# Attention rows in another order on Trainium2: scores up to two rows ahead, row maximum in parts, mask added by VectorE, and other load orders

**Trace summary.** The page is one execution under the profiler, slowest core; times in us unless marked ns, Lnnn a source line. Parts: engine busy times, 40 slices in busy tenths (PEclk is TensorE's granted clock), DMA queues, the critical chain, the costliest instruction groups (busy, mean ns, idle before and its releaser), DMA issues.

```text
span 3899.3 us, 57577 instructions; the slowest of 8 cores (3889.6 to 3899.3 us)
## 1 busy us (share of the span) xinstructions
PE 3466.0 (89%) x18080; PEld 1639.1 (42%) x18080; DVE 1963.9 (50%) x3382; ACT 1391.9 (36%) x2088; POOL 282.5 (7%) x516
## 2 busy tenths in 40 slices
PE   5999999999999999999958778887887787878799
PEld 3444444444444444444424344444444443444344
DVE  5577655555555555555524444434343444444243
ACT  5312333333333333333224343443434343434332
POOL 1000000000000000000000000000000000000011
PEclk9889999999999999999979999999999999999999
DMA  7334333333333333333552323232652323232797
GB/s 245 113 119 130 111 110 110 109 110 110 109 109 109 111 112 111 111 111 112 163 203 93 108 92 117 97 110 98 203 175 101 105 95 111 90 103 93 240 309 247
DMA packets 132869, 508.29 MB, mean 130 GB/s; under 512 B 19584, under 2 KB 19600, under 8 KB 122336
## 3 DMA queue, kind: packets, MB, share of 16 engines
q1 hardware_dynamic: 102528, 415.28, 34.0%
q0 software_dynamic: 30048, 89.33, 6.5%
HBM read 416.46 MB, written 88.08 MB: 129 GB/s over the span
## 4 chain that ended last, share of the span: by engine, by line
PE 77%; ACT 9%; issue 6%; DVE 5%; DMA 2%; DVEq 1%; ACTq 0%; SPq 0%; POOL 0%; POOLq 0%
PE psum L904 46%; PE psum L976 12%; ACT E_r L800 8%; PE psum L996 6%; PE psum L938 5%; PE psum L925 3%; PE psum L949 3%; DVE dg L677 2%; DVE mx L669 1%; PE psum L863 1%; DVE rl L674 1%; DMA sti<-dw 1%; DMA stf<-wv 1%; DMA YT<-y_scr 1%; ACT ET L809 0%
## 5 line engine op out<-in xcount | busy, mean ns | idle before, releaser
L904 PE MATMUL psum<-T,wS 128*128 128x512 f16 x3552 | 800.3, 382 | 0.0
L809 ACT CAST ET<-psum 128x512 f16<-128x512 f32 (+3 forms) x640 | 334.2, 522 | 918.5 <-PE psum L938 918.3
L976 PE MATMUL psum<-hE,Wd 128*128 128x512 bf16 x2048 | 571.5, 382 | 20.5 <-ACT dst L785 20.2
L976 PE MATMUL psum<-hO,Wd 128*128 128x512 bf16 x2048 | 569.7, 381 | 20.3 <-DMA hO<-h_scr 20.3
L669 DVE TENSOR_REDUCE mx<-psum 128x1 f32<-128x128 f32 (+15 forms) x256 | 330.6, 1291 | 439.1 <-PE psum L927 439.1
L904 PE MATMUL psum<-B,wA 128*128 128x512 f16 x2368 | 542.1, 382 | 0.0
L904 PEld LDWEIGHTS psum<-T,wS 128*128 128x128 f16 x3552 | 349.8, 98 | 426.4 <-issue 31.2
L938 PE MATMUL psum<-dg,E_r 128*128 128x128 f16 x2176 | 225.2, 218 | 322.2 <-DVE dg L677 317.7
L938 PEld LDWEIGHTS psum<-dg,E_r 128*128 128x128 f16 x2176 | 146.3, 97 | 571.5 <-issue 526.3
L904 PEld LDWEIGHTS psum<-B,wA 128*128 128x128 f16 x2368 | 233.3, 99 | 284.5 <-issue 22.1
L773 ACT ACTIVATE sil<-C_r,gs_c 128x512 bf16<-128x512 f32 x256 | 184.6, 722 | 438.1 <-DVE C_r L628 172.9
(11 more groups left out here) (87 smaller groups left out, 3134.7 us busy)
## 6 DMA issues: line engine op xcount, KB each, us to landing
sti<-dw SPq DMA_DIRECT2D x256, 512.0 KB, 3.2
sti<-gw SPq DMA_DIRECT2D x128, 512.0 KB, 5.2
sti<-uw SPq DMA_DIRECT2D x128, 512.0 KB, 4.6
h_scr<-h_r POOLq DMA_DIRECT2D x256, 128.0 KB, 2.0
stf<-wqk SPq DMA_DIRECT2D x40, 512.0 KB, 4.6
x_r<-x SPq DMA_DIRECT2D x16, 1024.0 KB, 8.0
hE<-h_scr SPq DMA_DIRECT2D x16, 1024.0 KB, 11.3
hO<-h_scr SPq DMA_DIRECT2D x16, 1024.0 KB, 17.0
```

What stands on the lines that cost most here:

```text
L809: e.copy(ET[r.unit % 2][:].rearrange("p (b h q) -> p b h q", b=16, h=2) [:, 4 * c:4 * c + nbk, r.h, :], bank(4, 0, 128 * nbk).rearrange("p ...
L904: mm = e.matmul(bank(pbank(n, pi, g)), w[LEFT[pi]][:, k * 128:(k + 1) * 128], RIGHT[pi][:, g * 4096 + k * 512:g * 4096 + k * 512 + 512], s ...
L976: mm = e.matmul(bank(6 + b), Wd[p % 4][:, (k % 8) * 128:(k % 8) * 128 + 128], hb[b][:, k * 512:(k + 1) * 512], start=(k == 0), stop=(k == 63))
```

**Starting point.**

| what | value |
|---|---|
| time, median of 3 runs | 3913.41 us (3913.34 to 3915.81) |
| the profiled execution | 3900.83 us, span of its slowest core 3899.3 us |
| mean granted TensorE clock, by core | 0.980 to 0.982 |
| TensorE matmuls busy | 3466.0 us, 89% of the span |
| VectorE, ScalarE busy | 1963.9 us (50%), 1391.9 us (36%) |
| TensorE busy from 195 to 2020 us (products) | 1775.12 of 1825 us |
| TensorE busy from 2730 to 3000 us (down and attention) | 216.80 of 270 us |
| TensorE busy from 3640 to 3700 us (change to the last stage) | 44.67 of 60 us |
| DMA from 0 to 97.5 us (input stage) | 245 GB/s, busy share 0.79 |

**Reference program.**

```python
xn = _layernorm(x)                                  # x: (8, 2048, 2048), one 2048 x 2048 a core
Q, K, V = xn @ Wq.T, xn @ Wk.T, xn @ Wv.T           # 16 query heads, 4 key/value heads, head size 128
Q, K = apply_rope(Q), apply_rope(K)
scores = einsum('bkgtd,bksd->bkgts', Q, K) / sqrt(128)
attn = softmax(where(causal, scores, finfo.min))
s = einsum('bkgts,bksd->bkgtd', attn, V) @ Wp.T
h = silu(xn @ Wg.T) * (xn @ Wu.T)                   # Wg, Wu: 8192 x 2048, (int32 - 128) * scale of the row
g = silu(h @ Wd.T)                                  # Wd: 2048 x 8192, likewise
out = x + s * g
```

**Modification.**

`attention_schedule` puts the scores of a row one or two rows ahead of its turns: two where the row and the two before it have at most 8 blocks (two such rows lie in separate halves of four PSUM banks), one otherwise. The exponential of the next row goes behind the copy of the first turn (two rows ahead) or of the last turn but one, and the turns of rows with two and more turns stand at other ticks. The mask is no longer a matmul with an identity into PSUM, but an addition by VectorE in PSUM. The maximum is taken for each 512 columns as their scores are done, then over the parts, negated in the same operation; the factor 1/sqrt(128) moves from maximum and exponential into the cast of the Wq pieces. In the input stage x is loaded ahead of the Wv pieces, which move to another queue and a later place in ScalarE's order, the values lag five tiles instead of three, and the sums over x (T1 to T4) are spread over several tiles. At the change to the down stage K is loaded earlier and the h pieces of both halves in another order; at the change to the last stage YT is loaded a quarter of the tokens at a time.

```diff
+def scores_after(k):
+
+    if k < 2:
+        return -1
+    return k - 2 if max(ROWS[k].nb, ROWS[k - 1].nb, ROWS[k - 2].nb) <= 8 else k - 1
+
+
 def attention_schedule():
     span = (0, 5, 7, 9, 11)
-    base, acc = [], 4.0
+    turn_at = ((), (0,), (0, 3), (0, 2, 5), (0, 2, 4, 7))
+    base, acc = [], 6.0
     for r in ROWS:
         base.append(int(acc))
         acc += 0.985 * span[r.nc]
@@ -79,28 +87,28 @@
     def put(table, tick, item):
         table.setdefault(tick, []).append(item)
 
-    put(pe, 0, ("S", 0, 0))
-    put(dve, 0, ("MX", 0, 0))
+    for k in range(2):
+        put(pe, 0, ("S", k, 0))
+        put(dve, 0, ("MX", k, 0))
     put(act, 0, ("EX", 0, 0))
-    put(dve, 3, ("DG", 0, 0))
     for r in ROWS:
         n, b = r.n, base[r.n]
-        put(pe, b, ("T", n, 0))
-        put(act, b, ("ET", n, 0))
-        if n + 1 < 256:
-            put(pe, b + 1, ("S", n + 1, 0))
-            put(dve, b + 1, ("MX", n + 1, 0))
+        put(dve, b - 1, ("DG", n, 0))
+        for c in range(r.nc):
+            put(pe, b + turn_at[r.nc][c], ("T", n, c))
+            if c == 0:
+                for k in (n + 1, n + 2):
+                    if 2 <= k < 256 and scores_after(k) == n:
+                        put(pe, b, ("S", k, 0))
+                        put(dve, b, ("MX", k, 0))
+            put(act, b + turn_at[r.nc][c], ("ET", n, c))
+            if n + 1 < 256:
+                early = scores_after(n + 1) < n
+                if c == (0 if early else max(0, r.nc - 2)):
+                    put(act, b + turn_at[r.nc][c], ("EX", n + 1, 0))
         if r.h == 0 and n > 0:
-            put(pe, b + 2, ("PV", r.unit - 1, 0))
-            put(dve, b + 3, ("Y", r.unit - 1, 0))
-        last = b + 1
-        for c in range(1, r.nc):
-            put(pe, b + 2 * c + 1, ("T", n, c))
-            put(act, b + 2 * c + 1, ("ET", n, c))
-            last = b + 2 * c + 1
-        if n + 1 < 256:
-            put(act, last, ("EX", n + 1, 0))
-            put(dve, base[n + 1] - 1, ("DG", n + 1, 0))
+            put(pe, b + 2 + r.nc // 3, ("PV", r.unit - 1, 0))
+            put(dve, b + 3 + r.nc // 3, ("Y", r.unit - 1, 0))
...
 
-        for tt in range(4):
+        for tt in range(10):
             load_x(tt)
-        for q in range(4):
+        for q in range(VP, VP + 4):
             load_piece(q)
-        for q in range(4, VP):
-            load_piece(q)
-        for tt in range(4, NT):
+        for tt in range(10, NT):
             load_x(tt)
-        for q in range(VP, DP0):
+        for q in range(VP + 4, VP + 4 * (NQK + 3)):
             load_piece(q)
 
         def load_k(kv):
             if kv >= 2:
-                e.wait_ge(pe_s, 64 * (kv - 1))
+                e.wait_ge(pe_s, T_FIRST[64 * (kv - 1)])
             else:
                 e.wait_ge(o_st, 64 * NQK)
                 ge(e, c12_d, 2 * NG if kv else 0)
                 ge(e, h_d, 8 * NJ if kv else 0)
             e.dma_start(Kb[kv % 2][:], qk_scr[kv]).then_inc(k_in[kv % 2], 16)
+
+        load_k(0)
+        for q in range(VP + 4 * (NQK + 3), DP0):
+            load_piece(q)
...
         for q in range(DP0, DP0 + 4):
             load_piece(q)
-        load_k(0)
-        load_h(0, 0, 0)
-        load_h(0, 0, 1)
         load_q(0)
-        load_h(0, 0, 2)
+        for pc in range(6):
+            load_h(0, 0, pc)
         load_v(0)
-        for pc in range(3, 8):
-            load_h(0, 0, pc)
         load_h(0, 1, 0)
         load_h(0, 1, 1)
         load_q(1)
+        load_h(0, 1, 2)
+        load_h(0, 1, 3)
+        load_h(0, 1, 4)
+        load_h(0, 1, 5)
+        for q in range(DP0 + 4, DP0 + 8):
+            load_piece(q)
+        load_h(0, 0, 6)
+        load_h(0, 1, 6)
+        load_h(0, 0, 7)
+        load_h(0, 1, 7)
         load_q(2)
-        for pc in range(2, 8):
-            load_h(0, 1, pc)
         load_q(3)
         load_k(1)
         load_v(1)
-        for p in range(4, DPN):
+        for p in range(8, DPN):
...
-        def load_yt(hd):
+        def load_yt0(hd):
             e.wait_ge(pe_dn, 248 + hd // 2 + 1)
             for i in range(2):
                 e.wait_ge(y_st[i], 32 * 2 * (hd // 2 + 1))
-            e.dma_start(YT[:, hd * T:(hd + 1) * T], y_scr[hd]).then_inc(yt_in[hd], 16)
+            e.dma_start(YT[:, hd * T:hd * T + 512], y_scr[hd][:, 0:512]).then_inc(yt_in[hd], 16)
+
+        def load_yt(ch):
+            e.dma_start(YT[:].rearrange("p (h t) -> p h t", h=16)[:, :, ch * 512:(ch + 1) * 512],
+                        y_scr[:, :, ch * 512:(ch + 1) * 512].rearrange("h p t -> p h t")).then_inc(ytc_in[ch], 16)
 
         def load_d(oc):
             if oc < 2:
@@ -423,11 +439,14 @@
             e.dma_start(xT[oc % 2][:], xt_d[oc * 128:(oc + 1) * 128, :]).then_inc(xT_in[oc % 2], 16)
 
         for hd in range(16):
-            load_yt(hd)
+            load_yt0(hd)
+        load_d(0)
+        load_yt(1)
         load_xt(0)
-        load_d(0)
+        load_yt(2)
+        load_yt(3)
+        load_d(1)
         load_xt(1)
...
     def gpsimd_program(e):
-        e.dma_start(idh[:], idh_d).then_inc(const_in, 16)
-        e.dma_start(idb[:], idb_d).then_inc(const_in, 16)
+        e.dma_start(idh[:], idh_d).then_inc(idh_in, 16)
+        e.wait_ge(x_in[2], 16)
+        for q in range(VP):
+            if q >= 4:
+                e.wait_ge(cast_a, q - 3)
+            e.dma_start(st_f[q % 4][:], wv_d[q]).then_inc(wv_in[q % 4], 16)
...
+        wide = 0
         for t in range(NTICK + 8):
             if t % 8 == 2 and t // 8 + 3 >= 4:
                 down_cast(t // 8 + 3)
@@ -664,11 +695,24 @@
                 if kind == "MX":
                     r = ROWS[k]
                     w0 = r.bank * 512
-                    e.wait_ge(pe_s, k + 1)
                     ge(e, ex_a, k - 1)
-                    e.tensor_reduce(mx[k % 2][:], psum[:, w0:w0 + 128 * r.nb], AX, OP.max).then_inc(mx_d, 1)
-                    e.wait_ge(mx_d, k + 1)
-                    e.tensor_scalar(nm[k % 2][:], mx[k % 2][:], -SC, None, OP.mult).then_inc(nm_d, 1)
+                    for c in range(r.nc - 1):
+                        e.wait_ge(pe_s, T_FIRST[k] + c + 1)
+                        e.tensor_reduce(mxp[k % 2][:, c:c + 1], psum[:, w0 + 512 * c:w0 + 512 * c + 512],
+                                        AX, OP.max).then_inc(mx_d, 1)
+                    wide += r.nc - 1
+                    diag = psum[:, w0 + 128 * r.nb - 128:w0 + 128 * r.nb]
+                    e.wait_ge(pe_s, T_FIRST[k] + r.nc)
+                    e.tensor_tensor(diag, diag, neg[:], OP.add).then_inc(mk_d, 1)
+                    e.wait_ge(mk_d, k + 1)
+                    tail = psum[:, w0 + 512 * (r.nc - 1):w0 + 128 * r.nb]
+                    if r.nc == 1:
+                        e.tensor_reduce(nm[k % 2][:], tail, AX, OP.max, negate=True).then_inc(nm_d, 1)
+                        continue
+                    e.tensor_reduce(mxp[k % 2][:, r.nc - 1:r.nc], tail, AX, OP.max).then_inc(mx_d, 1)
+                    wide += 1
+                    e.wait_ge(mx_d, wide)
+                    e.tensor_reduce(nm[k % 2][:], mxp[k % 2][:, 0:r.nc], AX, OP.max, negate=True).then_inc(nm_d, 1)
...
-            if n < NQK:
+            if n < 2:
                 e.copy(dstw[:], st_f[q % 4][:]).then_inc(cast_a, 1)
+            elif n < NQK:
+                e.activation(dstw[:], st_f[q % 4][:], AF.Identity, scale=SC).then_inc(cast_a, 1)
             else:
...
-            if tt < 4:
-                cast_v(2 * tt)
-                cast_v(2 * tt + 1)
-            if tt >= 4:
-                v_evac(tt - 4)
+            if 2 <= tt < 6:
+                cast_v(2 * tt - 4)
+                cast_v(2 * tt - 3)
+            if tt >= 7:
+                v_evac(tt - 7)
         tp_evac(NT - 1)
         for i in range(4):
             cast_piece(0, i)
-        for tt in range(NT - 4, NT):
+        for tt in range(NT - 7, NT):
             v_evac(tt)
...
-                    e.activation(E_r[k % 2][:, 0:128 * r.nb], psum[:, w0:w0 + 128 * r.nb], AF.Exp, scale=SC,
+                    e.activation(E_r[k % 2][:, 0:128 * r.nb], psum[:, w0:w0 + 128 * r.nb], AF.Exp,
                                  bias=nm[k % 2][:], accum_out=lsum[k % 2][:]).then_inc(ex_a, 1)
...
             transposes(tt)
-            if tt >= 3:
-                values(tt - 3)
-        for tt in range(NT - 3, NT):
+            if tt >= 5:
+                values(tt - 5)
+        for tt in range(NT - 5, NT):
             values(tt)
...
             for c in range(r.nc):
                 hi = min(cols, 512 * c + 512)
-                last = c == r.nc - 1
                 e.matmul(psum[:, w0 + 512 * c:w0 + hi], q, Kb[r.kv % 2][:, 512 * c:hi],
-                         start=True, stop=not last)
-            e.matmul(psum[:, w0 + cols - 128:w0 + cols], idb[:], neg[:],
-                     start=False, stop=True).then_inc(pe_s, 1)
+                         start=True, stop=True).then_inc(pe_s, 1)
```

(66 more changed lines are left out.)

**Outcome.** Faster: a run takes 6.7% less time than it did.

| what | before | after |
|---|---|---|
| runs that the ratio compares | 3913 to 3916 us | 3652.32 and 3655.73 us |
| ratio of these runs, 95% interval | | 0.9335 (0.9308 to 0.9362) |
| median of all four runs each | 3914.61 us | 3684.21 us |
| profiled execution, span of its slowest core | 3900.83, 3899.3 us | 3712.69, 3711.2 us |
| VectorE instructions | 3382 | 3958 |

The ratio makes the change 260 us faster than 3914 us. It leaves out two of the four runs of the changed kernel, the profiled one (3712.69 us) and one of 3968.44 us, which had a lower granted clock on some or all cores and took longer, and one of the four of the kernel before (4068.13 us). In the profile of the changed kernel the mean granted TensorE clock was 0.959 to 0.966, where the kernel before had 0.980 to 0.982; the products took 1861 us on the slowest core, against 1811.

What follows compares the result with a forecast made beforehand. The prediction took TensorE as the bound, held up in attention by each row's series before the next diagonal. Its sum was 3913 - 180 (waits) - 17 (mask) - 16 (stage changes) - 3 (input) = 3697, said as 3700 us, range 3640 to 3780.

Steps and rivals of the forecast that it cites:

- The bound and the mechanism: Attention stage: one row's series makes TensorE wait 291.7 us; short rows wait for the maximum, the longest for ScalarE's queue.
- What would remain: Attention stage: 110 us of diagonal waits stay, 10 to 20% for rows up to 8 blocks, perhaps half for longer ones.
- The size of the gain: Whole kernel: from 3913 us to 3697 us, stated as 3700 us.
- the 180 us put on the waits: Attention stage, 2020 to 3640 us: TensorE's 291.7 us of diagonal waits shrink to 110 us, a gain of 180 us.
- The mask off TensorE, 17 us gained: Attention stage: 247 mask matmuls go, each costing nearer 0.07 than the 0.22 us shown, 17 us in all.
- the way to a slower kernel: Attention rows: VectorE's small operations and copies behind the exponential make 1.5 us waits a row, 3971 us; chance of slower 0.04.
- The maximum in parts: Attention stage, longer rows: the maximum runs beside the scores but costs a little more than its 2.29 us.
- Stage changes, 16 us gained: Changes to down and last stage: waits for hO (20.3 us) and YT (20.95 us) shrink, by 8 us each.
- The 20.95 us taken for YT: Change to the last stage: counted as waiting for YT, of which 8 us would be gained.
- The input stage, 3 us: Input stage: bound by its loads, the change there gives 3 us.

**Why the prediction came out as it did.**

The main cause of the 260 us is that TensorE no longer waits for the diagonal of the next row as before: 317.7 us in 237 waits became 106.0 us in 140. The largest single part of it is one move in ScalarE's order, the exponential of the next row ahead of the copy of the last turn. Made alone in the old kernel it gained 100 us; taken back alone in the new one it lengthened the down stage (in which the down product and attention share TensorE) by 129 us. With the attention part of the change alone, and all loads as before, the kernel took 0.9341 of the time before, where the whole change took 0.9335.

**The bound and the mechanism: right.** The prediction took the series of one row (scores, maximum, exponential, diagonal, turn) as the bound of the attention stage, saw that short rows waited for the maximum and the longest ones for ScalarE's queue, and expected both to ease. The runs bear this out: with the second row of lead taken back the down stage was 60 us longer, and the waits of short rows rose from 49.5 to 88.0 us; with the exponential behind the last copy again the waits of long rows were back at 79.3 and 104.5 us (78.7 and 104.1 before). The longest rows had no idle time before their exponential because the engine had idled before the copies in front of it.

**What would remain: right in sum, not in its parts.** 110 us of shown waits were expected, 106 us came. Short rows (up to 8 blocks) were to keep 10 to 20%; they kept 49.5 of 135 us, 37%. Long rows were to keep half and kept 56.6 of 182.8 us, 31%. The two errors cancelled, which is luck. The error on short rows is not in the series that the prediction looked at: VectorE makes the diagonals in one queue with the conversion of the down weights, and 27.1 us of the 49.5 are five waits during which VectorE itself waited for a piece of weights; before it was one wait, 21.7 us. Without them the short rows kept 22 of 113 us, 20%. The prediction had no term for these loads.

**The size of the gain: too small.** The forecast was 3700 us; the two runs that the ratio compares took 3652.32 and 3655.73 us. The failed step is the 180 us put on the waits, taken as 291.7 us less the remainder. It left out two things. It counted the stretch from 2020 us alone; the whole kernel had 317.7 us, and 21.7 of the 26 us outside are the one wait behind the piece of down weights. And a shown wait is shorter than the true stall: a matmul of 512 columns is shown 0.38 us long but the next starts 0.22 us after it, so each wait hides 0.16 us. 97 waits fewer make 16 us, and 317.7 - 106.0 + 16 is 228 us, not 180. The starts of matmuls agree: where TensorE waited for the diagonal, what passed between two starts beyond their usual distance sums to 356 us before and 129 us after. Of the rest of the 267 us by which the down stage became shorter, 20 are the wait for hO and 14 the mask matmuls, less 10 more of waiting for a Q; some 15 us lie in stretches that no wait shows. The Trainium skill, Perfetto Trace Analysis, section "Identifying the Most-Contended Engine", holds that busy time of pipelined matmuls is a poor measure of distance from the limit; the trace agrees that it misleads, with its 0.38 us shown and 0.22 us between starts.

**The mask off TensorE, 17 us gained: wrong in sign.** The matmul's size was nearly right: in the trace of the kernel before, the matmul behind a mask started 0.056 us after it (the median), 14 us over 256 rows. But the addition that took its place stood in the series in front of the exponential. With the mask on TensorE again the down stage was 18 us shorter, so the addition cost about 32 us of stalls for the 14 us that it freed. The prediction named this cost (small VectorE operations in front of the next diagonal) only as the way to a slower kernel and left it out of its sum.

**The maximum in parts: no gain.** The prediction let it run beside the scores at slightly more cost. With one maximum over the whole row the down stage was 8 us shorter, a small difference, but all cores show it. A maximum over 128 columns took 292 ns and one over 512 took 692 ns, which is 1.04 ns a column (400 / 384) and leaves, as an estimate, about 0.16 us that each operation costs before its columns count (292 - 128 x 1.04 = 159 ns). A row of 9 blocks took 2.36 us from its first maximum to its exponential, where one maximum and its scaling had taken 1.82 us, and the earlier start was spent: from the start of its scores to the exponential it took 2.84 us against 2.70. The Trainium skill, Perfetto Trace Analysis, section "Optimizing Scalar/DVE Operations", says that breaking up instructions may let work complete sooner where VectorE is not saturated but makes others wait; here, with VectorE 55% busy, it brought no gain.

**Stage changes, 16 us gained: half right.** At the change to the down stage the new order was worth 17 us (8 us expected), by the kernel with the attention part alone, whose down stage was 17 us longer. At the change to the last stage it cost about 8 us or a little more instead of gaining 8: the last stage took 254.2 to 257.5 us in four kernels with the new loads and 246.0 to 247.7 us in three with the old. The 20.95 us taken for YT were the time of a transfer, from issue to landing, and not idle time of TensorE, which had waited 1.8 us for weights and 13.5 us in ten pieces for YT, each new head as it landed. With a quarter of the tokens loaded first, the first 16 matmuls start as early, but TensorE then stands still for each quarter. Timeline of TensorE in the kernel with the mask put back on it, which has the new order of loads (in brackets the idle time before):

```profile
3338.21 3.40 PE L1046 MATMUL psum<-YT,Wp 128*128 128x512 f16 x15 [1.82 <-ACT Wp L869]
3344.41 0.38 PE L1046 MATMUL psum<-YT,Wp 128*128 128x512 f16 x1 [2.80 <-DMA YT<-y_scr]
3356.97 5.08 PE L1046 MATMUL psum<-YT,Wp 128*128 128x512 f16 x16 [12.18 <-DMA YT<-y_scr]
3367.21 5.08 PE L1046 MATMUL psum<-YT,Wp 128*128 128x512 f16 x16 [5.16 <-DMA YT<-y_scr]
3378.53 11.85 PE L1046 MATMUL psum<-YT,Wp 128*128 128x512 f16 x42 [6.24 <-DMA YT<-y_scr]
```

The waits sum to 26.4 us, and 16 matmuls behind one of them take 5.08 us where 16 in the running stream of the products take 3.62. The old order had ten waits for YT of up to 2.2 us, 13.5 us in all.

**The input stage, 3 us: nothing.** It took 124.8 us with the old order and 125.0 to 127.1 us with the new.

**What stays open.** Exponential order (129 us), second row of lead (60 us) and loads (17 us) make 206 of the 267 us of the down stage, and mask and parts cost 18 and 8 us. Such numbers do not simply add up, as the exponential's move gained 100 us made alone and 129 us taken back. Some 60 us and more are left for scores right behind the first turn, the other ticks of the turns, of the product with V and of its copy, the factor moved into the cast, and effects of moves made together. These were not run apart. How much of the 27 us behind the down weights another order of loads would give back was not run either.

**What to carry to other kernels.**

An instruction without idle time before it can still be what is late: look at the idle time in front of its predecessors on the same engine, and ask whether they had to be ahead of it. Work moved off the busiest engine pays only if it does not land in the series that this engine waits for; 0.06 us a row taken off TensorE cost some 0.13 us of stalls a row. A wait for a result can be its maker's wait for something else: before a wait is put down to a series, look at what held up the engine that ended it. When a gain is read from waits, add what pipelined instructions hide in each of them, and read from a transfer's row when its reader really stood still.

**What the runs showed of the hardware.**

Waits for data cost more than their length here. The first 41 us of the last stage in the kernel with the mask put back on TensorE, and the rest of it (start and end, length, busy time of TensorE, weight loads, VectorE, ScalarE and GpSimd, then the granted clock, DMA share and GB/s):

```profile
3338.00:3379.00 41.00, 14.41 (x50) 5.52 (x51) 4.16 (x6) 6.97 (x9) 1.83 (x4) 0.77 1.03 266
3379.00:3585.00 206.00, 206.00 (x945) 92.89 (x944) 77.78 (x116) 68.96 (x87) 31.41 (x58) 0.99 0.95 293
```

The granted clock was 0.77 over the stretch with the waits for YT, so for a part of it at the 1.2 GHz level, and 0.99 when TensorE ran without a pause. The old order of loads shows the same in a shorter stretch: the first 20 us of the last stage had 0.68 in the kernel with the attention part alone.
